# Value products in two groups of eight heads per batch, between the scores and the transposes of a head pair

**Trace summary.** One profiled execution on the slowest core, in us unless ns is written; L12 is line 12 of the kernel. 1 busy time (PEld: TensorE's weight loads), 2 busy tenths in 40 slices (PEclk: granted clock), 3 DMA queues, 4 the chain that ended last, 5 costly groups with the idle time before them and its releaser, 6 DMA issues.

```text
span 604.1 us, 16724 instructions
## 1 busy us (share of the span) xinstructions
PE 575.1 (95%) x5219; PEld 520.6 (86%) x5219; DVE 496.5 (82%) x1680; ACT 288.2 (48%) x570; POOL 353.4 (59%) x335
## 2 busy tenths in 40 slices
PE   1769999999999999999999999998999999999998
PEld 1758888888888888888888888787999999999998
DVE  7768999999999999999999999984665766676564
ACT  0415655656556556565565566565243234224330
POOL 5458888789789789788788788992112112111200
PEclk9978999999999999999999999999999999999999
DMA  8498977777786796797787786600000100000011
GB/s 300 148 126 141 153 115 122 140 94 141 139 102 131 140 111 122 139 109 134 128 112 141 109 126 125 81 19 1 18 17 17 35 17 17 32 20 17 17 36 35
DMA packets 56958, 56.29 MB, mean 93 GB/s; under 512 B 4420, under 2 KB 55784, under 8 KB 56936
## 3 DMA queue, kind: packets, MB, share of 16 engines
q1 hardware_dynamic: 56016, 54.54, 53.2%
q10 hardware_dynamic: 920, 1.47, 0.7%
HBM read 35.02 MB, written 20.97 MB: 93 GB/s over the span
## 4 chain that ended last, share of the span: by engine, by line
PE 90%; DVE 5%; DMA 2%; issue 2%; POOL 1%; ACT 0%; SPq 0%; DVEq 0%; POOLq 0%
PE trans_ps L827 18%; PE scores_ps L815 10%; PE attn_ps L841 10%; PE attn_ps L773 5%; PE attn_ps L772 5%; PE attn_ps L774 5%; PE job_y L772 3%; PE job_y L781 3%; PE scores_ps L772 3%; PE trans_ps L772 3%; PE job_x L772 3%; PE trans_ps L774 3%; PE scores_ps L774 3%; PE trans_ps L773 3%; PE scores_ps L773 3%; PE job_x L774 2%
## 5 line engine op out<-in xcount | busy, mean ns | idle before, releaser
L288 POOL TENSOR_TENSOR shifted<-shifted,row_max 128x512 f32<-128x512 f32 x256 | 272.7, 1090 | 65.2 <-DVE row_max L598 63.5
L598 DVE CUSTOM_DVE_ANT_0 shifted<-scores_ps,bias 128x256 f32<-128x256 f32 x512 | 185.9, 418 | 16.4 <-PE scores_ps L815 14.4
L382 ACT ACTIVATE probs_t<-trans_ps 128x512 f32<-128x512 f32 x256 | 150.2, 598 | 89.5 <-PE trans_ps L827 84.0
L827 PE MATMUL trans_ps<-ident,shifted 128*128 128x128 f32 x1024 | 154.5, 273 | 0.0
L815 PE MATMUL scores_ps<-stack 96*128 96x256 f32 x512 | 121.6, 320 | 6.9 <-DMA stack<-qk_parts 4.3
L827 PEld LDWEIGHTS trans_ps<-ident,shifted 128*128 128x128 f32 x1024 | 119.5, 141 | 0.0
L359 ACT ACTIVATE hT<-job_y,mod 128x256 f32<-128x256 f32 x64 | 32.6, 560 | 126.0 <-PE job_y L781 110.6
L815 PEld LDWEIGHTS scores_ps<-stack 96*128 96x128 f32 x512 | 79.2, 195 | 12.1 <-issue 4.8
L277 POOL TENSOR_TENSOR ln_rs<-ln_ve,minus_half 128x2 f32<-128x2 f32 x32 | 22.4, 700 | 112.5 <-DVE ln_ve L495 112.4
L841 PE MATMUL attn_ps<-probs_t,v_ones 128*32 128x256 f32 x1024 | 68.5, 385 | 0.7 <-ACT probs_t L382 0.7
L772 PE MATMUL attn_ps<-w_hi,gelu_hi 128*128 128x256 f32 x240 | 68.6, 286 | 0.0
(11 more groups left out here) (135 smaller groups left out, 1257.5 us busy)
## 6 DMA issues: line engine op xcount, KB each, us to landing
qk_parts<-qk SPq DMA_DIRECT2D x64, 256.0 KB, 2.3
stack<-qk_parts SPq DMA_DIRECT2D x128, 128.0 KB, 6.3
stack<-qk_parts SPq DMA_DIRECT2D x32, 256.0 KB, 4.5
tokens<-in_x_dram SPq DMA_DIRECT2D x16, 256.0 KB, 6.4
out_dram<-result SPq DMA_DIRECT2D x15, 256.0 KB, 2.1
probs_t<-in_L_cond_Wmlp_dram SPq DMA_DIRECT2D x1, 1024.0 KB, 9.1
result<-in_L_cond_Wmlp_dram SPq DMA_DIRECT2D x4, 256.0 KB, 6.7
shifted<-in_L_cond_Wqkv_dram SPq DMA_DIRECT2D x1, 768.0 KB, 6.6
```

Of the source, the lines that this page charges most:

```text
L288: pool.tensor_tensor(s, s, row_max[:, u, :].unsqueeze(2).to_broadcast([P, 2, S]), ALU.subtract).then_inc(shift_done, 1)
L382: act.activation(probs_t[:, 2 * (p % 4) + kt], trans_ps[kt][:], ACT.Exp).then_inc(exp_done, 1)
L598: dve.tensor_tensor_reduce(out=shifted[:, u % 8, k], in0=scores_ps[qt][:, k], in1=bias[:, qt], scale=1.0, scalar=-FLT_MAX, op0=ALU.add, op ...
L827: last = pe.transpose(trans_ps[kt][:, k, qt * P:(qt + 1) * P], shifted[:, 2 * (p % 4) + qt, k, kt * P:(kt + 1) * P], ident[:])
```

**Timings so far.**

| what | value |
|---|---|
| time, median of three | 606.22 us (605.79 to 606.79) |
| profiled execution: its own time, and its span | 606.01 us, 604.1 us |
| TensorE matmuls (PE) busy | 575.1 us, 95% |
| VectorE (DVE) busy | 496.5 us, 82% |
| GpSimd (POOL) busy | 353.4 us, 59% |
| ScalarE (ACT) busy | 288.2 us, 48% |
| chain that ended last, TensorE's share | 90% |
| mean granted TensorE clock | 0.988 of full |

**Reference program.**

```python
h = adaln(x, c, Wss1, bss1)                       # layer norm, scaled and shifted by the condition
q, k, v = split_heads(h @ Wqkv + bqkv)            # 16 heads of 16
scores = q @ k.T / sqrt(16) + attn_mask + attn_bias
scores = where(key_padding, big_neg, scores)
attn_out = softmax(scores) @ v
x = x + attn_out @ Wproj + bproj
h2 = adaln(x, c, Wss2, bss2)
return x + gelu(h2 @ Wmlp1 + bmlp1) @ Wmlp2 + bmlp2
```

**Patch.**

`attend(b, g)` does the value products of heads 4g to 4g+3. Before, the four calls of a batch stand at the end of four steps, and in each step the two halves alternate: two scores, four transposes, two scores, four transposes. After, each step issues its four scores, then its eight transposes; in steps 3 and 7 two calls of `attend` stand between them.

```diff
                     for half in range(2):
                         if cur:
                             scores(b, s, half)
+                    if s == 3 and prev:
+                        attend(b - 1, 2)
+                        attend(b - 1, 3)
+                    if s == 7 and cur:
+                        attend(b, 0)
+                        attend(b, 1)
+                    for half in range(2):
                         if s >= 3 and cur:
                             transpose_scores(b, s - 3, half)
                         if s < 3 and prev:
                             transpose_scores(b - 1, s + 5, half)
-                    if s == 1 and prev:
-                        attend(b - 1, 2)
-                    if s == 3 and prev:
-                        attend(b - 1, 3)
-                    if s == 5 and cur:
-                        attend(b, 0)
-                    if s == 7 and cur:
-                        attend(b, 1)
```

**Outcome.** Change in run time: +0.64%.

The changed kernel took 611.0 us (median of six runs, 610.54 to 612.63) beside 606.7 us for the kernel before on the same chip: a ratio of 1.0064, 95% interval 1.005 to 1.0077. Its profiled execution has a span of 608.7 us, where the one before had 604.1 us. The MLP stage runs as it did: its first output addition starts at 436.70 us after the change and 432.10 us before, so the loss lies in the attention stage.

The account below looks back on a forecast made before the run. TensorE bounds the attention stage at 23.18 us a batch, then VectorE at 22.22 us; with waits the period is about 22.55 us. Saving 0.63 us over 15 batches, 9 us, takes 606.2 to 597 us, range 591 to 607.

Parts of the forecast that it names:

- some tenths: Attention stage, each batch: waits between TensorE, VectorE and ScalarE cost some tenths of a microsecond, making the period about 22.55 us.
- The saving from fewer switches between scores and transposes: TensorE, all eight attention steps: second score pair falls from 0.31 to 0.24 us, 0.6 us a batch.
- The saving from fewer entries to the value products: TensorE, attention: two of four entries vanish, 0.19 us each plus about 0.07 us on leaving, together 0.5 us a batch.
- The bound taken from VectorE: Attention stage: VectorE's 22.22 us a batch takes over as limit, so at most 0.96 us a batch can be gained.
- The strongest rival: Attention steps 3 and 7: delayed exponentials expose a 1.00 us value group twice a batch, near 621 us; slower 0.22.

**Why the prediction was wrong.**

The prediction said 597 us, a gain of 9 us, in a range of 591 to 607 us; the change lost 4.3 us and took 611.0 us. It had VectorE set the pace of the attention stage at 22.55 us a batch: 22.22 us of work and "some tenths", 0.33 us in its sum, of waits. Measured were 23.61 us: 22.71 us of work, 0.50 us of waits and 0.40 us of gaps between VectorE's own instructions, which the prediction had put at nothing without a reason.

**The main cause.** The loss comes from the order of step 7, the last of a batch's eight steps (0 to 7, one for each pair of heads). TensorE fills two score banks in turn and VectorE empties them; in step 7 VectorE frees the two about 0.7 us apart. Alternating (two scores, four transposes, two scores, four transposes), TensorE did four transposes in between. Issuing four scores first, it stands idle for about 0.45 us (its two score pairs start 0.69 us apart, and one pair takes 0.24 us), and the four transposes come afterwards, in front of what VectorE needs next: the output projection, which VectorE adds to the tokens, and the next batch's scores. With those four transposes alone put back between the score pairs, both pairs of value groups staying where the change has them, the kernel took 605.5 us where the changed one took 611.0 us (0.27% less than the kernel before, in place of 0.64% more), a batch took 23.18 us where it took 23.61 us, and VectorE's wait for the projection, 0.50 us in every batch, was gone from the batches. With the order of step 7 alone changed in the old kernel it took 612.1 us, 5.2 us longer than the old kernel beside it; there the wait that grew was VectorE's for the scores of step 2 in the next batch, from 0.51 to 0.95 us.

**The step-7 pair is the other part, and the two do not add.** The two value groups in a row (a value group is the value products of four heads) also stand behind the last scores of step 7, and VectorE waited 0.50 us a batch for the projection behind it. From the start of the last score pair to the end of the projection TensorE took 3.38 us before (217.27 to 220.65 us) and 4.64 us after (219.02 to 223.66 us): one value group and four transposes more. VectorE has its own work for most of this time, so taking out either is enough to end the wait: with the step-7 pair alone undone the kernel took 608.7 us, with its order alone undone 605.5 us. With both undone it took 607.6 us. In the two runs with the pair undone, a value group is back in step 5 and VectorE waits about 0.5 us a batch for the scores of step 6, so a batch took 23.39 us in either, more than the 23.18 us with the order alone undone.

**The saving from fewer switches between scores and transposes, put at 0.07 us a step or 0.6 us a batch, does not exist.** The prediction took the 0.31 us that two scores need after transposes for a cost of the switch. In a step without a value group, four scores and eight transposes take 1.26 us grouped and took 1.27 us alternating. The second pair of scores did get shorter, but eight transposes in a row take 0.79 us, not twice 0.35.

**The saving from fewer entries to the value products was about right,** 0.5 us a batch by the prediction: 0.19 us for each of two entries, and an estimate of 0.07 us on leaving. The prediction gave no row for the estimate, but four transposes of the attention output did take 0.42 us behind a value group (214.66 to 215.08 us) and 0.35 us behind other transposes (215.94 to 216.29 us, after the change). A single group had added 1.19 us to the four transposes ahead of it (207.88 to 209.42 us, less 0.35). A pair adds 2.1 us (208.36 to 211.71 us, less 1.26), so a pair saves about 0.3 us, and the two of a batch 0.6 us.

**The bound taken from VectorE, 22.22 us a batch, was the step that misled most about a gain.** It was VectorE's busy time, and the prediction took the other 0.96 us of the old batch's 23.18 us as time that could be given back. Only 0.51 us of that was a wait for another engine, the scores of step 2 in the kernel before:

```profile
204.82 0.42 DVE L598 CUSTOM_DVE_ANT_0 shifted<-scores_ps,bias 128x256 f32<-128x256 f32 x1 [0.51 <-PE scores_ps L815]
```

The other 0.45 us are gaps between VectorE's own instructions. And in the changed kernel, where this wait is gone, VectorE's work is 0.49 us longer, 0.40 us of it in the layer norm's two instructions that follow step 2 and run beside GpSimd's subtraction of the row maxima. These two in the kernel before, on VectorE, and GpSimd's subtractions of steps 1 and 2:

```profile
206.99 1.20 DVE L502 TENSOR_SCALAR xhat<-tokens,ln_mv,ln_rs 128x256 f32 x2
```

```profile
202.92 2.04 POOL L288 TENSOR_TENSOR shifted<-shifted,row_max 128x512 f32<-128x512 f32 x2 [0.78 <-DVE row_max L598]
...
205.68 2.04 POOL L288 TENSOR_TENSOR shifted<-shifted,row_max 128x512 f32<-128x512 f32 x2
```

The same two in the changed kernel:

```profile
208.39 1.60 DVE L502 TENSOR_SCALAR xhat<-tokens,ln_mv,ln_rs 128x256 f32 x2
```

```profile
204.82 2.04 POOL L288 TENSOR_TENSOR shifted<-shifted,row_max 128x512 f32<-128x512 f32 x2 [0.78 <-DVE row_max L598]
...
207.48 2.04 POOL L288 TENSOR_TENSOR shifted<-shifted,row_max 128x512 f32<-128x512 f32 x2
```

In both, VectorE ends 0.47 us after GpSimd does (208.19 against 207.72, 209.99 against 209.52); starting earlier beside it only made them longer. GpSimd has one short layer-norm instruction of 0.70 us between the two steps and no idle time to speak of, so from its start in step 1 to the end of VectorE's two instructions 5.27 us passed before (202.92 to 208.19) and 5.17 us after (204.82 to 209.99). Of the 0.51 us that VectorE no longer waits there, only 0.10 us came back. In the MLP stage, with GpSimd idle, the two take 0.73 us. The Trainium skill's page "SBUF — State Buffer", section "Who interferes with whom", says that VectorE in some of its modes and GpSimd share a pair of ports as an exclusive lock, so that one waits for the other's whole instruction; these rows agree, but no run here separated that from another reason. So even where VectorE waits for no engine, with step 7 alternating in the changed kernel, it is busy for 22.71 us and a batch takes 23.18 us, as before the change. With VectorE's program as it is, what TensorE saved did not shorten these batches.

**The strongest rival was a different one.** It had both steps that gained value products, 3 and 7, delay ScalarE's exponentials and what VectorE waits for behind them, with a value group of 1.00 us exposed twice a batch, at 621 us. VectorE did wait behind the pair of step 7, but once a batch, 0.50 us, and for the projection. ScalarE's waits for transposes grew from 84.0 to 157.9 us in all, but that is not what cost the time: restoring four transposes in step 7 brought the old time back while the pairs stayed, with 124.5 us of these waits left. The prediction's own "some tenths" of a microsecond of waits was near the 0.50 us measured, but set against a gain that was not there.

**What to carry to other kernels.**

Where two engines hand two banks back and forth, alternating work can be worth more than the switches cost, since the other work fills the wait for the second bank: here it filled 0.45 us, and the switches cost nothing that showed. Look for the last instruction that a neighbour releases in each round and count what stands between it and the neighbour's next input; work moved behind that point can cost time even if the total shrinks. A second engine's busy time is not the length of its program: add the gaps between its own instructions and what it will collide with when it starts earlier.

**What the runs showed of the hardware.**

- Entering the value products in column tiles costs time each time: four transposes took 0.54 us ahead of them and 0.35 us ahead of scores, and the 32 matmuls of two groups in a row took 1.86 us, while those of one took 1.00 us. The Trainium skill's page "TensorEngine Tiling (Array Packing)", section "Key Properties", says that changing the tiling mode drains TensorE; the trace agrees in direction.
- Eight transposes of 128 x 128 in a row, each with its own weight load, take 0.79 us before another kind of matmul starts, and four behind scores 0.35 us, so four behind four others (0.44 us) are no cheaper.
- The same two normalizing instructions of VectorE took 0.73 us with GpSimd idle, and 1.20 us before and 1.60 us after the change beside GpSimd's subtraction, ending 0.47 us after it both times.
- A wait is partly hidden in TensorE's rows: where two score pairs start 0.69 us apart in place of 0.24 us, the trace names 0.19 us of waiting. The spacing of starts tells the rest.
